# Expert outputs added by indirect DMAs onto the output, and expert weights split in pieces during attention

## The chip, the cores and the metric

One core of one Trainium2 chip runs the whole program. The metric is the device time of the kernel in microseconds, lower is better. Engines that matter: TensorE (PE, with its weight loads PEld), VectorE (DVE), ScalarE (ACT), GpSimd (POOL), SyncE (SP, here only an issuer of DMAs) and the 16 DMA engines.

## The reference, cut to what matters

32 images of 3x96x96 are cut into 36 patches of 768 values, embedded to 256, given two extra tokens, and so make 32 x 38 = 1216 tokens. One layer of attention (16 heads of 64, causal inside an image) and one layer of a mixture of 8 experts, two experts a token, follow; all in float32.

```python
h = _L0_tok_ref(x, W, b, class_token, pos_emb)
h = jnp.concatenate([cls_tok (broadcast), h], axis=1)
h = h + _L0_attn_ref(_layernorm(h), w_q, w_k, w_v, w_u, b_u)
h = h + _L0_ffn_ref(_layernorm(h), W_router, W_gate, b_gate, W_up, b_up, W_out, b_out)

# _L0_ffn_ref(residual, ...)
router_probs = softmax(residual @ W_router)
top_k_probs, top_k_idx = top_k(router_probs, 2)
top_k_probs = top_k_probs / (sum(top_k_probs) + 1e-08)
expert_weights = top_k_probs scattered to 8 columns
hidden = silu(residual @ W_gate[e] + b_gate[e]) * (residual @ W_up[e] + b_up[e])
expert_out = hidden @ W_out[e] + b_out[e]
output = sum over e of expert_weights[:, e] * expert_out[e]
```

Each expert has W_gate and W_up of 256x512 and W_out of 512x256.

## The kernel before, in words

Matrix products are taken in three parts (`three`, L887 to L891): each float32 operand is held as a rounded high part and the low rest, and hi*hi, hi*lo and lo*hi are summed in PSUM. So every weight matrix must be split: the high part by a copy, the low part by a subtraction, before TensorE can use it.

The tokens are worked in four groups of 8 images (304 tokens, three sub-blocks of 114, 114 and 76). A list of steps, written out by `turn_steps` (L299 to L379), is the order of each engine in a turn: step number t issues the scores `S` of head group t, the transposes `PT` of t - 2, the product with V (`AV`) of t - 3, and between them the embedding of the next group, the projection, the routing of the last group (`choose`, `place`) and so on. Every engine walks the same list in order and does its part of each entry. A first turn only embeds; `LOOP` is run three times (`Fori`) and `LAST` once. In the looped turn SyncE loads the images of the group after next (`load_x`, L541). In the looped turns GpSimd scatters the normalised rows of the group before to `Xs`, a table in DRAM with a region per expert (`scatter`, L649), with positions computed on VectorE in `place` (L1232). The residual stays in SBUF in `H`, 12 blocks.

After the last group the counts per expert are known (`tab`). The rows of each expert are padded to blocks of 128. There are 23 blocks in this run (L605 loads rows 23 times). `clear_tails` (L505) writes zero rows behind each expert's rows. Then every engine runs, for each expert, a loop over its blocks: SyncE loads the rows `xs` of a block from `Xs` (L605), as soon as the transposes of the block before are done; TensorE does gate and up of block j, the row transposes of block j + 1 (L1103), the output product of block j - 1 (`outputs`, L1106) and the hidden transposes of block j (L1127). VectorE adds biases, multiplies gate and up into `hid` (L1462), takes low parts, and adds the output bias into `ysb` (L1452); ScalarE does Silu and high parts and stores `ysb` to `Ys` in DRAM (`store_y`, L860).

The weights of experts 0 and 1 are loaded raw by SyncE near the end of the third looped turn and split in `LAST`. Those of experts 2 to 7 are loaded raw by GpSimd (`load_expert`, L484) on its own DMA queue into `raws`, two experts ahead; when an expert ends, ScalarE makes the high parts of gate and up (L841), VectorE that of W_out (L1441), and GpSimd the three low parts (L672).

At the end GpSimd gathers for each token block its row of the first and of the second expert from `Ys` (L733, 12 gathers each); VectorE multiplies each by its routing weight and adds it to `H` (L1491), and SyncE stores the 12 blocks to the output (L613).

## Time and profile before

| | us |
|---|---|
| median of 3 runs | 529.67 (528.95 to 531.72) |
| the profiled execution: time | 529.05 |
| the profiled execution: span, first to last instruction | 527.0 |
| attention, three looped turns | 60.6 to 279.9, some 73 each |
| last turn | 279.9 to 344 |
| routing of the last group, no block yet | 344 to 362.4 |
| 23 expert blocks | 362.4 to 494.8 |
| gathers, weighted adds, stores | 494.8 to 527.0 |

Busy over the span: TensorE 423.2 us (80%), VectorE 282.8, ScalarE 207.0, GpSimd 170.9. Mean granted TensorE clock 0.919. HBM read 32.48 MB, written 12.22 MB.

In the rows further down, times count from the start of the span. An instruction row of the timeline has start, duration, engine, line, operation, output<-inputs, count, and in brackets the idle time before it with what ended it. A row of an engine with a q (SPq) is an issuing instruction; a row of SPq that merges several issues spans from the first to the last. Durations of matmuls overlap, as they are pipelined.

### The profile page before, as it was taken

The page shows a single profiled execution, that of the slowest core. Times are in us where ns is not written, and L with a number is a line of the kernel's source. Part 1 is how long each engine was busy: PE and PEld are TensorE (multiplying, and loading weights), DVE is VectorE, ACT ScalarE, POOL GpSimd, SP SyncE. Part 2 cuts the span into 40 slices and gives each one's busy share as a digit, 9 for nine tenths or more (in the row PEclk, how much of TensorE's full clock was granted, in tenths as well). Part 3 has the DMA queues.
Part 4 walks back from the last instruction along what each step waited for, and adds up shares of the span by engine and source line. Part 5 has one row for each costly group of instructions (what it writes and reads, how often), then busy time and mean ns, then how long its engine had stood idle before and what let it go on. Part 6 is the DMA issues. An engine that isn't in the chain of part 4 may idle for free.

```text
span 527.0 us, 10139 instructions
## 1 busy us (share of the span) xinstructions
PE 423.2 (80%) x3032; PEld 371.0 (70%) x3032; DVE 282.8 (54%) x837; ACT 207.0 (39%) x533; POOL 170.9 (32%) x153
## 2 busy tenths in 40 slices
PE   1543999999999999999999998614999999799300
PEld 1533888998889898889988888513887887688300
DVE  2647056563176652474731656560777775677432
ACT  0530566333665334654334557110344342342100
POOL 3045004120004210041200055434075195552873
PEclk9975999999999999999999997955999999999855
DMA  6791012000021000010510012036545557332333
GB/s 211 249 318 53 0 38 66 16 2 1 0 67 48 0 0 0 0 31 16 191 48 1 1 49 82 0 130 207 180 121 170 181 163 242 87 84 67 88 100 111
DMA packets 30016, 45.07 MB, mean 86 GB/s; under 512 B 5988, under 2 KB 21111, under 8 KB 29847
## 3 DMA queue, kind: packets, MB, share of 16 engines
q1 hardware_dynamic: 16022, 22.46, 13.0%
q0 software_dynamic: 7776, 15.09, 9.5%
q10 hardware_dynamic: 6192, 7.21, 4.9%
q8 instruction: 12, 0.20, 0.2%
q14 instruction: 14, 0.11, 0.1%
HBM read 32.48 MB, written 12.22 MB: 85 GB/s over the span
## 4 chain that ended last, share of the span: by engine, by line
PE 57%; issue 13%; DVE 8%; DMA 7%; POOL 6%; SPq 4%; ACT 3%; ACTq 0%; POOLq 0%; DVEq 0%
PE bank L889 12%; PE bank L891 11%; PE bank L890 10%; PE bank L975 8%; PE bank L999 5%; POOL raws L733 5%; PE bank L986 3%; DMA PP<-in_L_attn_w_u_dram 3%; PE bank L1127 2%; DVE Wkl L1167 2%; PE bank L970 2%; DMA Ys<-ysb 2%; DMA xs<-Xs 1%; DVE hid L1462 1%; PE bank L1011 1%
## 5 line engine op out<-in xcount | busy, mean ns | idle before, releaser
L655 POOL DMA_INDIRECT Xs<-xn,pos_i x30 | 33.9, 1130 | 138.6 <-DVE pos_i L1248 131.0
L1339 DVE TENSOR_REDUCE rowmax<-bank 114x4 f32<-114x456 f32 (+1 forms) x48 | 27.6, 576 | 62.6 <-PE bank L975 60.7
L803 ACT ACTIVATE PP<-bank,nmax 114x114 f32<-114x114 f32 (+1 forms) x192 | 50.4, 356 | 7.8 <-DVE nmax L1343 5.6
L975 PE MATMUL bank<-KT,QT 64*114 64x114 f32 (+1 forms) x384 | 45.8, 259 | 0.0
L975 PEld LDWEIGHTS bank<-KT,QT 64*114 64x114 f32 (+1 forms) x384 | 37.8, 165 | 10.7 <-issue 10.7
L999 PE MATMUL bank<-V,PP 114*114 114x65 f32 (+1 forms) x384 | 41.7, 253 | 0.0
L999 PEld LDWEIGHTS bank<-V,PP 114*114 114x114 f32 (+1 forms) x384 | 39.4, 173 | 0.0
L672 POOL TENSOR_TENSOR Wgl<-raws,Wgh 128x1024 fp32r<-128x1024 f32 x8 | 19.1, 2391 | 56.5 <-ACT Wgh L841 51.9
L733 POOL DMA_INDIRECT raws<-Ys,posy_i x24 | 29.0, 1209 | 16.5 <-issue 16.5
L791 ACT ACTIVATE V<-bank 114x512 f32<-114x512 f32 (+1 forms) x24 | 14.3, 596 | 47.3 <-PE bank L891 47.3
L813 ACT ACTIVATE PP<-bank 114x456 f32<-114x456 f32 (+1 forms) x48 | 24.4, 509 | 19.4 <-PE bank L986 19.3
L889 PE MATMUL bank<-Woh,hTh 128*128 (+1 forms) x96 | 29.3, 305 | 1.9 <-DVE hTl L1466 1.9
L889 PE MATMUL bank<-Wuh,OTh 128*114 128x256 f32 (+1 forms) x96 | 28.0, 292 | 1.9 <-DVE OTl L1172 1.9
L858 ACT ACTIVATE hTh<-bank 128x512 fp32r<-128x512 f32 x23 | 13.8, 598 | 39.1 <-PE bank L1127 39.1
L682 POOL TENSOR_TENSOR rstd<-veps,minus_half 114x1 f32<-114x1 f32 (+1 forms) x12 | 6.7, 555 | 67.7 <-DVE veps L1270 67.7
L889 PE MATMUL bank<-xTh,Wkh 128*128 128x304 f32 x64 | 20.8, 325 | 8.7 <-DVE Wkl L1167 8.7
L890 PE MATMUL bank<-Wul,OTh 128*114 128x256 f32 (+1 forms) x96 | 27.3, 284 | 0.0
L891 PE MATMUL bank<-Wuh,OTl 128*114 128x256 f32 (+1 forms) x96 | 27.3, 284 | 0.0
L890 PE MATMUL bank<-Wol,hTh 128*128 (+1 forms) x96 | 27.2, 284 | 0.0
L854 ACT ACTIVATE gact<-gsum 128x512 f32<-128x512 f32 x23 | 14.4, 627 | 32.5 <-DVE gsum L1457 32.5
L891 PE MATMUL bank<-Woh,hTl 128*128 (+1 forms) x96 | 27.1, 282 | 0.0
L986 PE MATMUL bank<-ident,PP 114*114 114x114 f32 (+1 forms) x192 | 25.5, 255 | 0.0
(200 smaller groups left out, 1263.9 us busy)
## 6 DMA issues: line engine op xcount, KB each, us to landing
X<-in_x_dram SPq DMA_DIRECT2D x25, 144.0 KB, 3.0
Ys<-zero SPq DMA_DIRECT2D x1, 3584.0 KB, 17.3
raws<-in_L_ffn_W_gate_dram POOLq DMA_DIRECT2D x6, 512.0 KB, 4.4
raws<-in_L_ffn_W_up_dram POOLq DMA_DIRECT2D x6, 512.0 KB, 5.2
raws<-in_L_ffn_W_out_dram POOLq DMA_DIRECT2D x6, 512.0 KB, 6.5
Ys<-ysb ACTq DMA_DIRECT2D x24, 128.0 KB, 1.8
xs<-Xs SPq DMA_DIRECT2D x23, 128.0 KB, 2.1
bgu<-in_L_ffn_b_gate_dram ACTq DMA_DIRECT2D x6, 256.0 KB, 3.9
```

The source lines that it names most:

```text
L655: pool.indirect_dma_start(out=Xs, out_offset=bass.IndirectOffsetOnAxis(ap=pos_i[0:NS[s], k, s:s + 1], axis=0), in_=xn2[0:NS[s], s, :], in_ ...
L672: pool.tensor_tensor(lo, raw[k][:, j * 1024:(j + 1) * 1024], hi.bitcast(F32), ALU.subtract).then_inc(s_wlo, 1)
L733: pool.indirect_dma_start(out=gath[k][0:n, b, :], out_offset=None, in_=Ys, in_offset=bass.IndirectOffsetOnAxis(ap=posy_i[0:n, b // NSUB, k ...
L803: ins = act.activation(Pr[0:n, r, h * n:(h + 1) * n], T.bank_of(("S", i))[0:n, h * n:(h + 1) * n], ACT.Exp, bias=nmax[0:n, r, h:h + 1], sc ...
L813: act.activation(PT[0:n, r, 0:4 * n], T.bank_of(use)[0:n, 0:4 * n], ACT.Copy).then_inc(s_tpact, 1)
L889: pe.matmul(dst, a_hi, b_hi, start=first, stop=False)
L890: pe.matmul(dst, a_hi, b_lo, start=False, stop=False)
L891: return pe.matmul(dst, a_lo, b_hi, start=False, stop=last)
L975: ins = pe.matmul(dst[0:n, h * n:(h + 1) * n], QT[r, half * 4 + h, t], KT[r, half * 4 + h, t], start=False, stop=(h == 3))
L986: ins = pe.transpose(T.bank_of(use)[0:n, h * n:(h + 1) * n], Pr[0:n, r, h * n:(h + 1) * n], ident[0:n, 0:n])
L999: ins = pe.matmul(T.bank_of(use)[0:n, h * (HD + 1):(h + 1) * (HD + 1)], PT[0:n, r, h * n:(h + 1) * n], V[0:n, s, (half * 4 + h) * 2 + par, :],
L1339: dve.tensor_reduce(rowmax[0:n, r, :], T.bank_of(use)[0:n, 0:4 * n].rearrange("p (h k) -> p h k", h=4), AX.X, ALU.max).then_inc(s_rm, 1)
```

## The change

The tables and the routing:

- A row of `Xs` grows from 256 to 272 columns (`ROW`): after the 256 values come the 8 routing weights of the token and its row number in the output, as an integer. `choose` part 4, moved from step 6 to step 4 of the turn, writes them into `xn2`; part 5 goes. Tail rows come from `pads`, whose ids start at 1216, beyond the output.
- In attention, when a block of `H` has its attention sum, SyncE stores it to the output (`store_rows`), 12 stores in all. `Ys`, `posy` and all that made them go, with the zero fill of `Ys`.

The experts' outputs:

- SyncE loads beside the rows of block j the 16 extra columns into `iw` (128 rows of 64 bytes).
- The routing weight goes into `hid` (a scalar operand per row) and, for the output bias, into `ysb`. `ysb` becomes a ring of four.
- GpSimd, for each block, copies the ids and the finished `ysb` and issues one indirect DMA of 128 rows with `compute_op=ALU.add` onto the output, after the one before has landed. Ids out of bounds are skipped. The number of these DMAs is rounded up to even.
- The final gathers, weighted adds and stores go.

The weights of experts 2 to 7:

- In each looped turn steps 0 to 11 end with a `piece`: a 128x512 part of one expert's raw weights. SyncE loads it to `praw` (256 KB, two buffers), ScalarE makes the high part, VectorE the low part (`phl`, one buffer), SyncE stores both (512 KB) to `WS` in DRAM. 36 pieces make six experts.
- In the expert stage SyncE loads them from `WS` in three DMAs of 1 MB per expert (`load_weights`), expert 2 before the first rows, expert e + 2 after the row loads of expert e, for e of 1 to 5, into three buffers. ScalarE, VectorE and GpSimd split nothing there.

```diff
+            def piece(g, t):
+                n = g * PIECES + t
+                store_piece(sp, n)
+                if n + 2 < (GROUPS - 1) * PIECES:
+                    load_piece(sp, n + 2)
...
+            for g in range(GROUPS - 1):
+                for t in range(4):
+                    piece(g, t)
+                if g < GROUPS - 2:
+                    sp.wait_ge(s_xr, (g + 1) * CHANNELS + CHANNELS)
+                    load_x(g + 2)
+                for t in range(4, 10):
+                    piece(g, t)
+                store_rows(LOOP, g, 0)
...
+        def store_piece(eng, n):
+            e, i = 2 + n // NPIECE, n % NPIECE
+            eng.wait_ge(s_plo, n + 1)
+            eng.dma_start(WS[e, :, :, i * PIECE:(i + 1) * PIECE].rearrange("a p n -> p a n"), phl[:].bitcast(F32)).then_inc(s_pst, 16)
...
+        def load_weights(eng, e):
+            k = e % 3
+            for i, done in enumerate((s_wg[k], s_wp[k])):
+                eng.dma_start(Wgp[k][:, :, i * 1024:(i + 1) * 1024].bitcast(F32),
+                              WS[e, :, :, i * 1024:(i + 1) * 1024].rearrange("a p n -> p a n")).then_inc(done, 16)
+            eng.dma_start(Wo[:, e, :, :].bitcast(F32), WS[e, :, :, 2048:3072].rearrange("a p n -> p a n")).then_inc(s_wo[k], 16)
...
+                    if kind == "piece":
+                        wait_first(act, s_pr[i % 2], g * (PIECES * 8) + (i // 2 + 1) * 16)
+                        if i:
+                            act.wait_ge(s_pst, g * (PIECES * 16) + i * 16)
+                        elif T is LOOP:
+                            act.wait_ge(s_pst, g * (PIECES * 16))
+                        act.activation(phl[:, 0, :], praw[:, i % 2, :], ACT.Copy).then_inc(s_phi, 1)
...
+                    if kind == "piece":
+                        dve.wait_ge(s_phi, g * PIECES + i + 1)
+                        dve.tensor_tensor(phl[:, 1, :], praw[:, i % 2, :], phl[:, 0, :].bitcast(F32), ALU.subtract
+                                          ).then_inc(s_plo, 1)
...
                     sp.wait_ge(s_bT, j + 1)
-                    sp.dma_start(xs[:], Xs[bass.ds(row, P), :]).then_inc(s_xs, 16)
+                    sp.dma_start(xs[:], Xs[bass.ds(row, P), 0:EMB]).then_inc(s_xs, 16)
+                    sp.wait_ge(s_iw, j * 16 + 16)
+                    sp.wait_ge(s_pads, 1)
+                    sp.dma_start(iw[:, bass.ds(j + 1, 1), :].rearrange("p a n -> p (a n)"),
+                                 Xs[bass.ds(row, P), EMB:ROW]).then_inc(s_iw, 16)
+                if 1 <= e < EXPERTS - 2:
+                    sp.wait_ge(s_u, at[e])
+                    load_weights(sp, e + 2)
...
+            def scatter_add(j, k, earlier):   
+                wait_first(pool, s_iw, j * 16 + 32)
+                pool.tensor_copy(idx[k][:], iw[:, bass.ds(j + 1, 1), EXPERTS:EXPERTS + 1].rearrange("p a n -> p (a n)")
+                                 .bitcast(U32)).then_inc(s_idx, 1)
+                wait_first(pool, s_ysb, j + 2)
+                pool.tensor_copy(res[k][:], ring(j + 1)).then_inc(s_res, 1)
+                wait_first(pool, s_idx, j + 1)
+                wait_first(pool, s_res, j + 2 + NRING)
+                if earlier is not None:
+                    wait_first(pool, s_sct[1 - k], earlier)
+                pool.indirect_dma_start(out=outd, out_offset=bass.IndirectOffsetOnAxis(ap=idx[k][:, 0:1], axis=0),
+                                        in_=res[k][:], in_offset=None, bounds_check=TOKENS - 1, oob_is_err=False,
+                                        compute_op=ALU.add).then_inc(s_sct[k], 16)
...
+                dve.scalar_tensor_tensor(out=hid[:], in0=gact[:],
+                                         scalar=iw[:, bass.ds(j + 1, 1), e:e + 1].rearrange("p a n -> p (a n)"),
+                                         in1=usum[:], op0=ALU.mult, op1=ALU.mult).then_inc(s_hid, 1)
```

## Rows read from the trace of the kernel before

**Rows 1.** Busy time by stage: engines' us (count), clock, DMA share, GB/s

```profile
133.80:206.90 73.10, 71.47 (x582) 64.15 (x581) 37.72 (x143) 35.90 (x111) 12.24 (x15) 1.00 0.07 21
...
362.40:494.80 132.40, 123.22 (x704) 103.56 (x704) 88.63 (x147) 48.08 (x82) 67.36 (x44) 0.97 0.48 146
```

**Rows 2.** Chain of waits, its last piece: start, us, what

```profile
518.80 4.43 DMA raws<-Ys,posy_i
```

**Rows 3.** Timeline, the last `ysb`

```profile
494.39 0.42 DVE L1452 TENSOR_TENSOR ysb<-bank,bo 128x256 f32<-128x256 f32 x1 [2.15 <-DMA Ys<-ysb]
```

**Rows 4.** Timeline of TensorE, hidden transposes of blocks 0, 7, 9 and 22

```profile
371.58 0.38 PE L1127 MATMUL bank<-ident,hid 128*128 128x128 f32 x2
...
408.55 0.33 PE L1127 MATMUL bank<-ident,hid 128*128 128x128 f32 x1
...
418.68 0.33 PE L1127 MATMUL bank<-ident,hid 128*128 128x128 f32 x1
...
490.22 0.33 PE L1127 MATMUL bank<-ident,hid 128*128 128x128 f32 x1
```

**Rows 5.** Line L1462: duration min/median/max in ns, first and last start

```profile
L1462 DVE TENSOR_TENSOR hid<-gact,usum x23: 691/717/1460, 370.6 to 489.5; 128x512 f32<-128x512 f32 x23
```

**Rows 6.** Groups by line: busy, mean ns, idle before

```profile
L688 POOL TENSOR_TENSOR H<-H,bu 114x256 f32 (+1 forms) x9 | 6.5, 727 | 10.0 <-DVE xn L1326 10.0
```

**Rows 7.** DMA issues: count, KB each, median us from issue to landing

```profile
Ys<-ysb ACTq DMA_DIRECT2D x24, 128.0 KB, 1.8
...
PP<-in_L_attn_w_u_dram SPq DMA_DIRECT2D x1, 1024.0 KB, 15.9
...
Xs<-xn,pos_i POOLq DMA_INDIRECT x30, 3.4
...
Wr<-in_L_ffn_W_router_dram SPq DMA_DIRECT2D x1, 8.0 KB, 15.5
```

**Rows 8.** Landing of DMAs on tile `raws`, 470 to 527 (the gathers)

```profile
DMA to landing us min/median/max: 3.5/3.9/5.5
```

**Rows 9.** Landing of the raw expert weight loads, line L486, 512 KB each

```profile
DMA to landing us min/median/max: 3.7/5.5/8.2
```

**Rows 10.** Landing of the row loads, tile `xs`, 128 KB each

```profile
DMA to landing us min/median/max: 1.9/2.1/5.6
```

**Rows 11.** Timeline, row transposes and the next row load

```profile
422.03 0.38 PE L1103 MATMUL bank<-ident,xs 128*128 128x128 f32 x2
...
422.62 0.33 SPq L605 DMA_DIRECT2D xs<-Xs  x1
```

**Rows 12.** Stretches with large loads; the last column is GB/s

```profile
28.20:31.90 3.70, 1.95 (x16) 1.52 (x14) 1.32 (x5) 1.96 (x2) 1.90 (x3) 1.00 0.89 285
...
255.30:265.20 9.90, 9.63 (x105) 9.21 (x103) 6.44 (x22) 4.32 (x14) 2.19 (x4) 1.00 0.89 311
258.00:261.00 3.00, 2.73 (x28) 2.59 (x29) 2.53 (x10) 1.29 (x6) 0.93 (x2) 1.00 1.06 392
```

**Rows 13.** Timeline of the second looped turn, steps 2 to 8

```profile
143.75 0.40 PE L970 MATMUL bank<-mask,identb 114*114 114x456 bf16 x1 [0.30 <-ACT KT L787]
...
145.15 0.30 DVE L1310 TENSOR_TENSOR pTl<-bank,pTh 128x144 fp32r<-128x144 f32 x1
...
163.39 0.59 ACT L791 ACTIVATE V<-bank 76x512 f32<-76x512 f32 x1 [1.57 <-PE bank L891]
...
163.88 0.54 ACT L813 ACTIVATE PP<-bank 114x456 f32<-114x456 f32 x1
...
164.73 0.29 PE L970 MATMUL bank<-mask,identb 76*76 76x304 bf16 x1
...
166.09 0.32 PE L999 MATMUL bank<-V,PP 114*114 114x65 f32 x2
```

**Rows 14.** Timeline of SyncE's issues, the same turn

```profile
146.99 5.14 SPq L544 DMA_DIRECT2D X<-in_x_dram  x6
```

More of the change, by code:

```diff
@@ L369, in turn_steps @@
                     add("rank", 0)
-                if t in (6, 7):
-                    add("choose", t - 2)
                 if t == 7:
@@ L377, in turn_steps @@
                     add("split", split_at.index(t))
+                if t < PIECES and following:
+                    add("piece", t)
             add("route", 2)
@@ L589, in _ @@
                 load_bias(sp, e, e)
+            for i in range(1, NSUB):
+                store_rows(LAST, GROUPS - 1, i)
             sp.wait_ge(s_mmdve, END["dve"])
@@ L725, in _ @@
[L725 to L736 removed]
+            pool.wait_ge(s_tab, 1)
@@ L1195, in step @@
                         wait_first(dve, s_ro, done[0])
-                h = [hot[:, bass.ds(turn, 1), k].rearrange("p a s e -> p (a s) e") for k in range(2)]
+                h = [hot[:, k] for k in range(2)]
                 if part == 0:
@@ L1221, in choose @@
                 if part == 4:
-                    step(dve.tensor_tensor(sm[:], tpr[:, :, 0], tpr[:, :, 1], ALU.add))
-                    step(dve.tensor_scalar(sm[:], sm[:], 1e-8, None, ALU.add))
+                    step(dve.scalar_tensor_tensor(out=sm[:], in0=tpr[:, :, 0], scalar=1e-8, in1=tpr[:, :, 1],
+                                                  op0=ALU.add, op1=ALU.add))
                     step(dve.reciprocal(ri[:], sm[:]))
-                    step(dve.tensor_tensor(pw[:], pr[:], bc3(ri[:]), ALU.mult))
-                if part == 5:
-                    for k in range(2):
-                        step(dve.tensor_tensor(tmp8[:], h[k], pw[:], ALU.mult))
-                        step(dve.tensor_reduce(wst[:, bass.ds(turn, 1), k].rearrange("p a s -> p (a s)"),
-                                               tmp8[:], AX.X, ALU.add))
+                    step(dve.tensor_tensor(weights, pr[:], bc3(ri[:]), ALU.mult), False)
+                    step(dve.tensor_copy(row_ids, idu[:]), False)
+                    step(dve.tensor_scalar(idu[:], idu[:], live_ids[:, 0:1], None, ALU.add))
             def place(turn, src, final=False):
@@ L1256, in place @@
                 step(dve.memset(live[:], 1.0))
+                step(dve.memset(live_ids[:], float(GT)))
             def reorder(c):
@@ L1394, in _ @@
             turn(LAST, GROUPS - 1)
-            for part in range(4):
+            for part in range(5):
                 choose(GROUPS, part)
```

284 lines of the change are left out of this document (139 added, 145 removed).

## The prediction

> **What bounds the kernel now.** I read the busy time by stage first. In a looped attention turn (the second of three alike) TensorE is busy 71.5 of 73.1 us, so whatever makes it wait there is paid in full [rows 1]. In the expert stage (362.4 to 494.8) it is busy 123.2 of 132.4. In the last 32.2 us it does nothing: the chain of waits ends with the gathers of GpSimd, 24 of them, the last issued at 518.80 with 4.43 us to its end [rows 2]. The last expert output, `ysb`, is written at 494.39 + 0.42 = 494.81 [rows 3]. That tail is what the change takes away.
>
> In the expert stage I took the hidden transposes (L1127) as the beat. Two undisturbed blocks take 10.13 us (408.55 to 418.68), one 5.07; block 0 has its beat at 371.58 and block 22 at 490.22, so 22 intervals take 118.64 us where 22 x 5.07 = 111.5 would do [rows 4]. The 7.1 us between fall to blocks that follow weight splits. `hid` on VectorE takes 0.69 to 0.72 us undisturbed and up to 1.46 beside a split [rows 5].
>
> The profiled execution has a span of 527.0 and a time of 529.05, so 2.05 us lie outside the span; the median of the runs is 529.67, 0.6 higher. I sum over the span and add 2.05 and 0.6.
>
> **The tail.** Removed: 24 gathers, 24 weighted adds, 12 final stores. Added after the last `ysb` at 494.81: a GpSimd copy of 128x256 (0.73 is what an add of 114x256 takes there [rows 6]; I take 0.6), then the accumulating indirect DMA of block 22, and, since the block count 23 is odd, a 24th one whose rows are all out of bounds and which waits for the one before. No accumulating DMA is in the trace. From below, the indirect scatters to `Xs` land 3.4 us after issue [rows 7]; from above, the gathers' slowest landing is 5.5 [rows 8]. I take 4.0 for the real one, near the scatter, since it writes memory in the same direction, and 3.4 for the empty one. With some 0.3 of register and semaphore steps at each of three places and 0.1 at the ends: 494.8 + 0.1 + 0.6 + 0.3 + 4.0 + 0.3 + 3.4 + 0.1 = 503.6. Gain 23.4 us (bounds 20 and 26). Before the tail these DMAs are one chain beside TensorE, some 4.3 us per block against a beat of 5.07, so they are hidden; the four-deep ring `ysb` gives slack. The stores of H rows to the output in attention issue from SyncE and take nothing from TensorE; their cover is SyncE's idle time there.
>
> **The splits leave the expert stage.** ScalarE, VectorE and GpSimd no longer split weights: minus 7.1 us, the whole excess over the beat. What is late next is `hid`, which is as long as its slack before TensorE's transposes. Its new form has a scalar operand from `iw` at a register address and one more wait, and GpSimd now copies 128x256 in each block. Unseen in the trace; between 0 and 0.3 us per block, I take 0.05 x 23 = 1.2. The earlier part 4 of `choose` and the last `live_ids` add 0.5 us on VectorE ahead of `tab`: plus 0.5. The 7 operations after `tab` that fed `posy` were hidden by SyncE's loads of bounds and leave at no gain. The 3.6 MB zero fill of `Ys` in the setup is behind the last attention weights in its queue: no gain either.
>
> **Weights ahead of rows in SyncE's queue.** This is the first cost that the change adds. Each of `load_weights(3)` to `(7)` puts 3.1 MB on the queue that then carries the next expert's rows `xs`. That a queue delivers in order is seen at the start: 8 KB of `Wr`, issued right behind 1 MB of w_u, took 15.5 us, as that took 15.9 [rows 7]. How long 3.1 MB take is seen at 255.3, where the raw weights of experts 0 and 1 are just as much: 9.9 us at 311 GB/s make 3.08 MB [rows 12], so about 10 us from the first issue. With R the start of the row transposes of a block, `xs` of the expert's last block is issued at R + 0.6 (422.03 and 422.62 [rows 11]), `iw` behind it at R + 1.2, the weights at R + 1.7. The queue is empty at R + 11.7; the next `xs`, 0.35 us of data with the end of its usual 2.1 [rows 10], lands at R + 12.9. TensorE wants it two beats after R, at R + 10.1. Stall 2.8 us, five times: plus 14.0. From below: a queue that lets the small transfer through costs 0. From above: at 285 GB/s, as for the attention weights at 28.2 to 31.9 [rows 12], 3.1 MB take 11 us plus 1 of start, and with the scatter and row traffic of two blocks (some 0.5 MB, 1.5 us) the stall is 6 us, 30 in all. Behind the stalled transposes stand the outputs of the same block and all of the next on TensorE. `load_weights(2)` goes behind `bo` and ahead of the tail fill and the first `xs`: together 4.2 MB, 11 us at 385 GB/s, and the stretch from the end of attention to the first block at 362.4 [rows 1], in which SyncE loads its bounds, is longer: nothing, with 2 us as upper bound.
>
> **Pieces in attention.** The second cost. Twelve pieces per looped turn go in order: ScalarE copies 128x512 (0.55, near the 0.59 of a V copy [rows 13]), VectorE subtracts (0.70, as `hid` [rows 5]), SyncE stores 512 KB, and ScalarE's next copy waits until that store has landed, since `phl` is single. A 128 KB store of `Ys` lands after 1.8 us [rows 7]; 384 KB more at 385 GB/s (392 seen [rows 12]) add 1.0: 2.85 with rounding. With three hops of 0.1: 4.4 us a link. The steps of a turn are shorter: step 2 starts at 143.75 and step 8 at 164.73, 21.0 us for six [rows 13]. Behind the waiting copy on ScalarE are the copies of transposed probabilities that TensorE needs next. In order: the subtraction of piece 1 comes after the `x` operations (145.15 + 0.30 [rows 13]) and ends at 146.2, its store has landed at 149.0, so ScalarE copies piece 2 at 149.1, piece 5 at 162.3, piece 6 at 166.7. After piece 6 ScalarE still has a V copy (0.59) and PT (0.54): 168.4. TensorE wants it at 166.09 [rows 13]: 2.3 us late. From step 8 on the steps hold the embeddings and are longer than a link, so nothing more is late. In the first two turns SyncE also issues six X loads after piece 3, 5.14 us [rows 14], which holds the store of piece 4 by 1.5 and with the drain by 2.2: 4.5 us late. Sum 2.3 + 4.5 + 4.5 = 11.3, plus 11. Added work itself (12 x 0.55 on ScalarE, 12 x 0.70 on VectorE, minus some 2.5 of parts 4 and 5 of `choose`) lies beside TensorE: they are busy 36 and 38 of 73 us [rows 1]. Bounds: 0, if the slack is larger than one step; and 25, with a landing of 3.7 us, the least that 512 KB reads show [rows 9].
> The Trainium skill, "DMA: Bandwidth & Descriptors", section "Anatomy of one DMA — SWDGE (gpsimd) path", fits a DMA's time as about 2.0 us plus bytes over 436 GB/s. By it the store would land after 3.2 us instead of 2.85 (an estimate from that page). For the 128 KB store of `Ys` it gives 2.3, where the trace has 1.8, so here the trace does not agree.
>
> **Sum.** 503.6 - 7.1 + 1.2 + 0.5 + 14.0 + 11.0 = 523.2; with 2.05 and 0.6: **526 us**.
>
> **Rivals.**
> 1. Both queue waits are mostly hidden. The small row loads get past the weights, or TensorE's true slack is one block more; ScalarE runs further ahead than I think. For it: the row loads landed within 5.6 us even beside weight loads on another queue [rows 10]. Against it: `Wr`. Both costs at nothing give 526 - 25 = 501; half of them 513. I put it at 509. Chance 0.23.
> 2. The other side: rows behind weights cost more than their share. Place: the row transposes of each expert's last block; the price is 5 x (stall). It decides, against all gains, from a stall of 2.8 + (532.3 - 526) / 5 = 4.1 us. At 285 GB/s with 0.4 us of other traffic the stall is 5.1 and the time 526 + 11.5 = 537.5. For it: scatter, `iw` and bias loads share the engines in those stretches. Against it: 311 and 392 GB/s with large reads. Chance 0.20.
> 3. The accumulating DMAs are slower than the blocks. They read and write, one after the other. From the first at about 377.5, 24 of them reach the end of my span (523.2) at 6.1 us each; below that nothing changes, at 6.6 they end at 536 and the time is 538.5. For it: the slowest gather, 5.5. Chance 0.08.
> 4. A store of 512 KB lands later than its size asks for: 3.2 us, a third of the way from 2.85 to the 3.7 and more of the reads [rows 9]. A link is then 4.75 us, and piece 6 comes 1.4 to 1.7 us later in each of three turns: 526 + 5 = 531. For it: half of those reads took over 5.5; against it: the 1.8 of the small stores. Chance 0.07. The fit of the Trainium skill, cited above, gives the same 3.2.
> My own forecast has 0.42, within 517 to 535.
>
> **How the numbers follow.** A measurement of this kernel tells some 0.5%, 2.6 us, from no change: faster is below 527.0, slower above 532.3. Forecast: of its 0.42, 0.23 faster, 0.13 same, 0.06 slower. Rival 1: 0.23 faster. Rivals 2 and 3: 0.28 slower. Rival 4: 0.05 same, 0.02 slower. Faster 0.46, same 0.18, slower 0.36. The range 507 to 541 leaves out the lower part of rival 1 and the upper ends of 2 and 3; the forecast's own is 517 to 535.
>
> **What would show it.** The last `ysb` to the end of the span: about 9 us. A beat of 5.07 to 5.2 without idle ahead of L1127. Idle time of TensorE ahead of the row transposes, ended by the DMA of `xs`, five times, about 2.8 us each: 0 or 5 decides for rival 1 or 2. Looped turns of about 77, 77 and 75 us instead of 73, with ScalarE idle until the store of `WS`. The accumulating DMAs 5 to 6 us apart, waiting for `ysb` and not for each other. The prediction is wrong if the turns stay at 73 us, if the row transposes never wait, or if GpSimd's chain runs on long after the last `ysb`.

## The result, and the profile after

The changed kernel takes 563.57 us (median of 4, 560.58 to 566.74) against 529.45 (4 runs) beside it: a ratio of 1.0636, 95% interval 1.057 to 1.0702. It is slower. 526.0 was forecast, with 541 as the upper end of the range, so the prediction was wrong in sign and in size. Executions of a program fall at times into a slower state; all times compared here are from executions outside it. The profiled execution has a span of 561.5 us (527.0 before). By stage, from the timelines of TensorE and VectorE:

| stage | before | after | difference | forecast |
|---|---|---|---|---|
| start to the first score step | 60.3 | 63.0 | +2.7 | 0 |
| three looped turns | 219.3 | 246.7 | +27.4 | +11 |
| last turn and routing, to the first hidden transposes | 92.0 | 93.6 | +1.6 | +0.5 |
| 22 intervals of hidden transposes | 118.6 | 139.6 | +21.0 | +8.1 |
| last hidden transposes to the last `ysb` | 4.6 | 4.6 | 0 | 0 |
| tail | 32.2 | 14.0 | -18.2 | -23.4 |

Windows of the kernel after: bounds and length, busy us (count) of TensorE, its weight loads, VectorE, ScalarE and GpSimd, granted clock, DMA share, GB/s. Three turns, a piece of the second, the blocks, and two pieces of them:

```profile
63.00:145.70 82.70, 77.27 (x582) 68.43 (x580) 44.64 (x153) 43.36 (x122) 13.02 (x15) 0.94 0.43 138
145.70:227.50 81.80, 76.55 (x581) 68.04 (x580) 44.71 (x153) 43.34 (x122) 12.59 (x15) 0.94 0.42 138
227.50:309.70 82.20, 77.59 (x581) 69.25 (x580) 44.76 (x153) 43.38 (x122) 12.57 (x15) 0.92 0.49 159
...
164.90:175.20 10.30, 9.64 (x40) 8.29 (x41) 7.43 (x32) 4.30 (x12) 1.12 (x1) 0.50 0.67 216
...
403.28:542.88 139.60, 121.00 (x661) 101.14 (x661) 80.25 (x133) 35.51 (x66) 45.66 (x63) 0.94 0.60 173
422.00:430.00 8.00, 6.20 (x35) 4.78 (x33) 5.27 (x9) 2.24 (x4) 2.15 (x3) 1.00 0.96 373
431.10:434.50 3.40, 3.40 (x17) 3.35 (x17) 0.42 (x1) 0.39 (x1) 0.92 (x2) 0.51 0.53 80
```

A turn is some 9 us longer than in [rows 1], and TensorE is also 5 to 6 us busier with the same instructions: its granted clock is no longer 1.00. Each turn spends 10 to 14 us at half the clock, 1.2 instead of 2.4 GHz. In the second turn this begins with the wait that ends at 165.56 in the timeline. Timeline of the second turn (start, us, instruction, idle time before it and what ended it):

```profile
161.27 0.63 ACT L863 ACTIVATE phl<-praw 128x512 fp32r<-128x512 f32 x1 [0.87 <-DMA WS<-phl]
161.93 0.69 DVE L1359 TENSOR_TENSOR phl<-praw,phl 128x512 fp32r<-128x512 f32 x1 [1.27 <-ACT phl L863]
162.54 0.62 DVE L1419 TENSOR_REDUCE rowmax<-bank 114x4 f32<-114x456 f32 x1
164.97 0.31 DVE L1388 TENSOR_TENSOR pTl<-bank,pTh 128x144 fp32r<-128x144 f32 x1 [0.40 <-DVE A L1297]
...
165.56 1.01 PE L1064 MATMUL bank<-ident,PP 114*114 114x114 f32 x4 [1.63 <-DVE pTl L1390]
```

The link is there as forecast: a store issued at 158.25, the copy behind it at 161.27 (3.0 us for the landing, 2.85 forecast), the next store at 162.65, 4.40 us later. But the delay reaches TensorE by way of VectorE, which stands 1.27 us for `phl` and then has its row maximum, `choose` and `pTl` to do in order.

In the blocks TensorE waits for `xs` five times. Timeline, what SyncE issued ahead of the first of these waits, and the five row transposes:

```profile
419.29 1.15 SPq L525 DMA_DIRECT2D Wgp<-WS  x2
420.50 0.45 SPq L527 DMA_DIRECT2D Wo<-WS  x1
423.40 0.36 SPq L684 DMA_DIRECT2D xs<-Xs  x1
...
430.96 0.55 PE L1181 MATMUL bank<-ident,xs 128*128 128x128 f32 x2 [2.60 <-DMA xs<-Xs]
455.80 0.44 PE L1181 MATMUL bank<-ident,xs 128*128 128x128 f32 x2 [1.88 <-DMA xs<-Xs]
471.89 0.69 PE L1181 MATMUL bank<-ident,xs 128*128 128x128 f32 x2 [5.53 <-DMA xs<-Xs]
492.40 0.55 PE L1181 MATMUL bank<-ident,xs 128*128 128x128 f32 x2 [3.07 <-DMA xs<-Xs]
512.85 0.53 PE L1181 MATMUL bank<-ident,xs 128*128 128x128 f32 x2 [2.89 <-DMA xs<-Xs]
```

The chain of waits, two of the row loads (start, us until landed):

```profile
423.40 7.51 DMA xs<-Xs
461.41 10.44 DMA xs<-Xs
```

The five waits make 15.97 us. Without such a wait a block takes 5.35 to 5.52 us (one 5.19), 5.41 in the mean, where [rows 4] gave 5.07, and `hid` is longer than in [rows 5]. Behind the first wait the clock is at half for 3.4 us (431.10:434.50 above). The lines of `hid`, of the adding DMA and of the end (count: ns min/median/max, first and last start), with GpSimd's idle time (us, times) for one adding DMA before the next:

```profile
L1530 DVE SCALAR_TENSOR_TENSOR hid<-gact,iw,usum x23: 750/750/753, 402.5 to 542.1; 128x512 f32<-128x512 f32 x23
L809 POOL DMA_INDIRECT out_dram<-res,idx x24: 1554/1554/1612, 410.7 to 554.0; - x24
...
  DMA out_dram<-res,idx: 33.9, 11
...
L84 POOLq DRAIN  x1: 4482/4482/4482, 556.8 to 556.8; - x1
```

The tail in the timeline, adding DMAs of the 23rd block and the empty one:

```profile
550.12 1.55 POOL L809 DMA_INDIRECT out_dram<-res,idx  x1 [1.91 <-DMA out_dram<-res,idx]
553.96 1.55 POOL L809 DMA_INDIRECT out_dram<-res,idx  x1 [1.75 <-DMA out_dram<-res,idx]
```

### The profile page after: what moved, and what is told of

Read it like the earlier page. It is cut to its first block, busy times and chain, and to the rows that moved or that the text cites. A ratio compares the mean times of both kernels' runs of the same rounds, so it can differ in the third digit from the quotient of the medians.

```text
span 561.5 us, 10649 instructions
## 1 busy us (share of the span) xinstructions
PE 447.5 (80%) x3032; PEld 389.4 (69%) x3032; DVE 286.2 (51%) x826; ACT 218.7 (39%) x557; POOL 137.9 (25%) x168
## 4 chain that ended last, share of the span: by engine, by line
PE 40%; DMA 20%; issue 13%; DVE 12%; SPq 6%; ACT 4%; POOL 2%; DVEq 2%; POOLq 0%; ACTq 0%
PE bank L967 10%; PE bank L969 8%; PE bank L968 8%; DMA WS<-phl 8%; DMA xs<-Xs 8%; PE bank L1053 4%; DMA PP<-in_L_attn_w_u_dram 3%; PE bank L1077 2%; SPq L594 2%; PE bank L1206 2%; DVE Wkl L1245 2%; DVE hid L1530 2%; DVE phl L1359 2%; DVE usum L1526 2%; PE bank L1064 1%
## 5 line engine op out<-in xcount | busy, mean ns | idle before, releaser
L809 POOL DMA_INDIRECT out_dram<-res,idx x24 | 37.4, 1557 | 47.4 <-DMA out_dram<-res,idx 33.9
L1359 DVE TENSOR_TENSOR phl<-praw,phl 128x512 fp32r<-128x512 f32 x36 | 25.9, 720 | 42.4 <-ACT phl L863 42.4
L1419 DVE TENSOR_REDUCE rowmax<-bank 114x4 f32<-114x456 f32 (+1 forms) x48 | 27.5, 572 | 35.2 <-PE bank L1053 35.1
L1077 PE MATMUL bank<-V,PP 114*114 114x65 f32 (+1 forms) x384 | 44.3, 263 | 0.7 <-ACT PP L908 0.7
L1077 PEld LDWEIGHTS bank<-V,PP 114*114 114x114 f32 (+1 forms) x384 | 42.0, 183 | 1.1 <-ACT PP L908 1.1
L967 PE MATMUL bank<-Wgp,bTh 128*128 128x512 f32 x92 | 39.0, 423 | 1.0 <-DVE bTl L1508 1.0
L969 PE MATMUL bank<-Wgp,bTl 128*128 128x512 f32 x92 | 36.9, 401 | 0.0
L968 PE MATMUL bank<-Wgp,bTh 128*128 128x512 f32 x92 | 36.8, 400 | 0.0
L863 ACT ACTIVATE phl<-praw 128x512 fp32r<-128x512 f32 x36 | 22.7, 632 | 31.7 <-DMA WS<-phl 31.6
L1181 PE MATMUL bank<-ident,xs 128*128 128x128 f32 x48 | 10.3, 298 | 30.9 <-DMA xs<-Xs 30.9
L967 PE MATMUL bank<-Wo,hTh 128*128 (+1 forms) x96 | 31.5, 328 | 1.5 <-DVE hTl L1536 1.5
L1181 PEld LDWEIGHTS bank<-ident,xs 128*128 128x128 f32 x48 | 6.4, 145 | 35.5 <-DMA xs<-Xs 33.1
L968 PE MATMUL bank<-Wo,hTh 128*128 (+1 forms) x96 | 29.3, 305 | 0.0
```

The costliest lines, as they stand in the source:

```text
L809: pool.indirect_dma_start(out=outd, out_offset=bass.IndirectOffsetOnAxis(ap=idx[k][:, 0:1], axis=0), in_=res[k][:], in_offset=None, bounds ...
L967: pe.matmul(dst, a_hi, b_hi, start=first, stop=False)
L968: pe.matmul(dst, a_hi, b_lo, start=False, stop=False)
L969: return pe.matmul(dst, a_lo, b_hi, start=False, stop=last)
L1077: ins = pe.matmul(T.bank_of(use)[0:n, h * (HD + 1):(h + 1) * (HD + 1)], PT[0:n, r, h * n:(h + 1) * n], V[0:n, s, (half * 4 + h) * 2 + par, :],
L1359: dve.tensor_tensor(phl[:, 1, :], praw[:, i % 2, :], phl[:, 0, :].bitcast(F32), ALU.subtract).then_inc(s_plo, 1)
```

## The experiments

Each kernel ran in at least 4 runs beside the kernel before, whose medians were 529.9 to 530.7 us.

**1. Two stores in flight** (`e1_two_stores`).

```
-        praw = a("praw", [P, 2, PIECE]);  phl = a("phl", [P, 2, PIECE], F32R)
+        slots = a("slots", [P, 5, PIECE])      # 2 high halves; 3 raw pieces, each overwritten by its low half
-                            act.wait_ge(s_pst, g * (PIECES * 16) + i * 16)
+                            act.wait_ge(s_pst[i % 2], g * (PIECES * 8) + i // 2 * 16)
```

> All of the change stays; only the buffers of the pieces differ: five slots of 512 instead of four (two for the high halves, three for raw pieces, the low half is written over the raw one), so a piece waits for the store of the piece before the last, not of the last. Theory (the link through one pair of buffers, 4.4 us from one piece to the next, stalls TensorE in the short steps, and the clock falls after the stalls): the three looped turns go from 82.2 us each to 75 to 76 (73.1 before, plus what 0.63 us of ScalarE and 0.72 us of VectorE a step leave), so 19 to 22 us less in all, about 542 us. Rival (the work of the pieces itself, 1.35 us a step on ScalarE and VectorE, and their traffic of 140 to 160 GB/s slow every step): turns stay at 80 or more, over 557 us.

554.09 us, ratio 1.045 (1.04 to 1.05). The three turns:

```profile
62.70:142.10 79.40, 74.86 (x582) 66.64 (x580) 44.42 (x153) 42.88 (x122) 12.78 (x15) 0.96 0.44 144
142.10:222.90 80.80, 76.27 (x581) 67.90 (x580) 44.53 (x153) 42.80 (x122) 13.01 (x15) 0.94 0.43 140
222.90:300.70 77.80, 73.30 (x582) 65.11 (x580) 44.52 (x153) 42.53 (x122) 13.22 (x15) 0.98 0.51 168
```

Timeline, the longest wait of the second turn:

```profile
170.00 0.48 PE L977 MATMUL bank<-ident,Xr 112*128 112x112 f32 x3 [1.51 <-DVE pTl L1392]
```

A third of the turns' loss goes with the link (9 of 27 us). Two thirds stay with no piece waiting for a store: TensorE still waits for VectorE, 0.66, 1.51 and 1.01 us in the second turn. The waits over 0.6 us in the three turns still add to 9.6 us, against 10.4 after the change. What fell is TensorE's busy time, from 231.4 to 224.4 us, as the clock is at half for less long. Turns of 78 to 81 us lie between the theory and its rival.

**2. Weights on another queue** (`e2_weights_own_queue`).

```
-                if 1 <= e < EXPERTS - 2:            # SyncE
-                    sp.wait_ge(s_u, at[e]);  load_weights(sp, e + 2)
+                if 1 <= e < EXPERTS - 2:            # ScalarE, behind its blocks of the same expert
+                    act.wait_ge(s_u, at[e]);  load_weights(act, e + 2)
```

> The three loads of each of the experts 3 to 7 are issued by ScalarE, at the end of the same expert as before, instead of SyncE, whose queue also carries the rows. Theory (rows stand behind up to 3 MB in one queue: landings of 6.8 to 10.4 us at five places): rows land in under 4.5 us, the five waits of 1.9 to 5.5 us (16.0 us in all) shrink below 1 us each and the clock no longer falls after them; first to last hidden transposes 139.6 us become 122 to 126, about 546 us. Rival (memory bandwidth or the DMA engines themselves are taken by the 3 MB, whatever the queue): rows still land in 6 us or more, the blocks keep at least 135 us, over 557 us.

565.2 us, ratio 1.0673 (1.0613 to 1.0733); blocks 140.0 us. Timeline, ScalarE's last weight load of one expert and the wait that followed:

```profile
434.02 1.01 ACTq L527 DMA_DIRECT2D Wo<-WS  x1
...
442.84 0.69 PE L1181 MATMUL bank<-ident,xs 128*128 128x128 f32 x2 [2.27 <-DMA xs<-Xs]
```

Its row load in the chain of waits:

```profile
435.47 7.33 DMA xs<-Xs
```

Rows on SyncE's queue, weights on ScalarE's, and the row load still takes 7.33 us. The order within a queue, from which the prediction worked out these waits, is not needed for them; the rival holds. The five waits for rows shrink from 16.0 to 11.7 us, but two waits for weights (1.3 and 0.7 us) come in their place. The Trainium skill says why in "DMA: Bandwidth & Descriptors", section "Issuing engines are not separate DMA queues": transfers started by any engine run on the same 16 DMA engines and interleave. This trace agrees, with 7.33 us against 7.51.

**3. No empty adding DMA** (`e3_no_empty_add`).

```
-            scatter_add(0, 0, None);  scatter_add(1, 1, 16)
-            with pool.Fori(1, pairs) as p:                 # pairs = (blocks + 1) >> 1
+            with pool.Fori(0, ahead) as j:                 # ahead = 1 or 2, by the parity of blocks
+                scatter_add(j + 1, 0, None);  wait_first(pool, s_sct[0], j * 16 + 16)
+            ...                                            # then (blocks - 1) >> 1 pairs
```

> The accumulating DMAs run 1 or 2 ahead of the pairs by the parity of the number of blocks, so that no 24th, empty one follows the 23rd. Theory (the empty one costs its wait, 0.87 us of registers, 1.55 us of issue and its own landing behind the last real one): the end comes 5 to 6 us sooner, about 556 to 558 us. Rival (the end is set by the completion of the real ones, the empty one lands beside it): less than 1.5 us.

560.39 us, ratio 1.0604 (1.0541 to 1.0667), 3.2 us less than the change, with intervals that overlap; the tail of its profile is 10.2 us instead of 14.0. Timeline, the last adding DMA:

```profile
548.60 1.55 POOL L809 DMA_INDIRECT out_dram<-res,idx  x1 [1.88 <-DMA out_dram<-res,idx]
```

The line of the end:

```profile
L84 POOLq DRAIN  x1: 4401/4401/4401, 551.5 to 551.5; - x1
```

The empty one cost its issue-to-issue time, 3.8 us (550.12 to 553.96 in the tail above): less than the 5 to 6 of the theory, more than the 1.5 of its rival. What follows the last landing did not shrink: GpSimd's last instruction, a drain of 4.4 us.

**4. Plain product** (`e4_plain_product`).

```
-                dve.scalar_tensor_tensor(out=hid[:], in0=gact[:], scalar=iw[...], in1=usum[:], ...)
+                dve.tensor_tensor(hid[:], gact[:], usum[:], ALU.mult)
```

> Leaves the routing weight out of the product silu(gate) * up, which is again a plain product of two tensors that waits for no row weights (the bias of the output keeps its weight). Theory (the beat of a block, 5.36 to 5.45 us instead of 5.07, comes from the product's longer form and its place on the way to TensorE): 23 times 0.2 to 0.3 us, 5 to 7 us less, about 557 us. Rival (the form costs 0.04 us a block; the rest of the 0.33 us comes from GpSimd's copies and the accumulating DMAs beside it): 0 to 2 us less.

560.46 us, ratio 1.0559 (1.0512 to 1.0606), 3.1 us less than the change, between the theory and its rival. Without the routing weight the output is not that of the layer. Against the words above, the edit keeps VectorE's wait for the row weights: only the form of the product differs. The line `hid`, and TensorE's idle time (us, times) before the hidden transposes, 9.9 us in 34 after the change:

```profile
L1530 DVE TENSOR_TENSOR hid<-gact,usum x23: 691/692/693, 400.4 to 539.9; 128x512 f32<-128x512 f32 x23
...
  DVE hid L1530: 3.4, 19
```

Undisturbed blocks take 5.16 to 5.27 us instead of 5.35 to 5.52. So the product's form costs 0.06 us itself and some 0.2 us a block in all, a little over half of the excess over 5.07. All the blocks together take 139.5 us, as before the edit, as the waits for rows happen to add to 17.3 us in this execution. In experiments 10 and 12 the bias is plain too and `hid` no longer waits for row weights, and most undisturbed blocks are back at 5.05 to 5.15.

**5 and 6. Pieces out of the short steps** (`e5_pieces_moved`, one pair of buffers; `e6_moved_two_stores`, five slots).

```
-                if t < PIECES and following:
-                    add("piece", t)
+                if following:                       # PIECE_AT: 5: (0,1,8,9,10,12,13,14,15,16,17,18)
+                    add("piece", *(n for n, at in enumerate(PIECE_AT) if at == t))
+                                                    #           6: (0,1,8,8,9,14,15,15,16,17,18,18)
```

> Buffers as in the change; only the places of the 12 pieces of a turn differ: steps 0, 1, 8, 9, 10 and 12 to 18 instead of 0 to 11, one a step, none in the short steps 2 to 7, where VectorE is busy nearly all the time without them. Theory (VectorE and ScalarE have no room for 0.70 and 0.63 us in those steps; TensorE waits 3 to 4 us a turn for them, and its clock then falls for 10 us, which costs 5 us more): the three turns go from 82.2 us each to 73.5 to 75, 22 to 26 us less in all, about 539 us. Rival (the link of 4.4 us through one pair of buffers is what stalls, wherever the pieces stand, as the tail steps are 3.4 us each): turns of 79 or more, over 553 us.

> The five slots of the run with two stores, and the pieces at steps 0, 1, 8 (two), 9, 14, 15 (two), 16, 17 and 18 (two). Theory (room on VectorE and ScalarE, and no link): turns of 73.1 to 74.5 us, about 538 us. Rival (the link alone, or the DMA traffic of 140 to 160 GB/s, holds the turns up): no better than the run with two stores alone, 79 us a turn, 554 us.

591.1 us (1.1161, 1.1113 to 1.121) and 570.25 us (1.0775, 1.0722 to 1.0828): both worse than the change. Windows of the second turn of experiment 6, up to step 11 and behind it:

```profile
145.90:195.00 49.10, 48.62 (x388) 43.08 (x387) 29.40 (x112) 29.68 (x90) 9.47 (x10) 1.00 0.34 112
195.00:230.20 35.20, 25.50 (x196) 22.77 (x194) 14.99 (x42) 12.73 (x32) 3.10 (x5) 0.86 0.49 167
```

Timeline, two rows of the later part:

```profile
212.83 0.63 ACT L871 ACTIVATE slots<-slots 128x512 fp32r<-128x512 f32 x1 [3.21 <-DMA slots<-in_L_ffn_W_gate_dram]
218.88 0.35 PE L1005 MATMUL bank<-ident,xn 76*128 76x76 f32 x2 [4.09 <-DVE xn L1469]
```

Half the theory held: up to the start of step 11 the turn takes 49.1 us, against 48.9 before the change, so without pieces the short steps are whole again. The stretch behind grew from 24.2 to 35.2 us. There ScalarE stands for the load of a piece (3.21 us), and behind it wait the projection, the norm and the transposes, which depend on one another. A piece must not stand in the order of ScalarE or VectorE ahead of anything that TensorE needs soon, and in the places tried that was so everywhere.

**7. Weights in halves** (`e7_weights_in_halves`).

```
+                if 2 <= e < EXPERTS - 1:
+                    load_rows(first, e * REGION);  load_second(sp, e + 1)     # up, half of Wo
                 with sp.Fori(first, at[e + 1]) as j:
                     ...
-                    load_weights(sp, e + 2)
+                    load_first(sp, e + 2)                                     # gate, half of Wo
```

> The 3 MB of an expert's weights go in two halves of 1.5 MB, on the same queue: one behind the last row block of an expert, the other behind the first row block of the next. Theory (the 3 MB take 7.7 us from 2 us after their issue, at about 400 GB/s, and a row block issued 5.4 us after them, on whichever queue, lands when they are through; up to 4.9 us of landing are hidden, and 1.5 MB are through 0.3 us after the next issue): all row blocks land in under 4.9 us, no wait of TensorE for rows, no fall of the clock; first to last hidden transposes 139.6 us become 119 to 121, about 543 us. Rival (it is the traffic beside the rows, weights, biases, accumulating DMAs together, that holds them): the waits stay above 8 us in sum, 550 us or more.

551.51 us, ratio 1.0425 (1.0368 to 1.0482). Window of the blocks:

```profile
405.80:527.10 121.30, 115.45 (x661) 95.44 (x661) 80.16 (x133) 35.51 (x66) 44.87 (x61) 1.00 0.70 199
```

Timeline, the only wait for rows over 0.3 us:

```profile
465.69 0.44 PE L1200 MATMUL bank<-ident,xs 128*128 128x128 f32 x2 [2.28 <-DMA xs<-Xs]
```

The same bytes in smaller bursts: 139.6 us become 121.3, and the clock is 1.00 throughout. The theory holds for the blocks. The edit does two things at once, it halves the burst and lets one row load go ahead of the second half; which of them does more was not tried. The median fell by 12 us, not by 18: in this execution the tail is 15.2 us (14.0 after the change), the turns are 1.8 us longer and the routing 1.2.

**8, 9 and 10. Combinations, and pieces by time** (`e8_all_four`: 6, 7 and 3; `e9_pieces_where_room`: five slots, steps 0, 1, 2, 3, 8, 8, 9, 9, 10, 12, 14, 16; `e10_all_five`: 9, 7, 3 and the weight on GpSimd).

```
+                pool.tensor_tensor(res[k][:], ring(m), wsel[...].broadcast_to([P, EMB]), ALU.mult)   # only in 10
```

> Two stores, pieces moved, weights in halves, and no empty accumulating DMA. Theory (each loss has its own place, so the gains add): 563.6 less 24, less 20, less 3.5, about 514 to 518 us, faster than the kernel before the change. Rival (a loss taken away in one place comes back in another, the beat of the blocks or the routing): 525 us or more.

> The five slots, and the pieces of a turn at steps 0, 1, 2, 3, 8 (two), 9 (two), 10, 12, 14 and 16: none in steps 4 to 7, where VectorE has no room, and no more than one in 3 to 4 us behind step 12, where loads of the pieces could not follow before. Theory (both losses of the turns, VectorE's and ScalarE's work in the short steps and the loads and stores that a piece waits for, need the pieces spread by time): turns of 73.5 to 75.5 us, no fall of the clock in them, 20 to 26 us less than the change in all, about 540 us. Rival (pieces cost their 1.3 us of ScalarE and VectorE in turn wherever they stand): 77 us a turn or more, 550 us.

> Pieces as in the run with room, weights in halves, no empty accumulating DMA, and the routing weight taken off VectorE: ScalarE copies the block's column of weights, GpSimd's copy of the output becomes a product with it, and the product silu(gate) * up and the addition of the bias are plain again. Theory (losses add): setup and routing 3 us over the kernel before the change, turns 3 us over it, blocks 118 to 120 us against 118.6, the end 22 us under it: 512 to 517 us. Rival (GpSimd's product of 128 x 256 and the accumulating DMAs are then the slowest of a block, or the gains overlap): 522 us or more.

554.05 us (1.0452, 1.041 to 1.0493), 566.64 us (1.0712, 1.0646 to 1.0778) and, for experiment 10, 548.73 and 555.02 us, too few to give an interval. In 8 the blocks keep their gain (120.8 us) and the turns do not (83.7 to 85.7 us), as its rival had it. In 9 TensorE waits again behind step 11, in every turn at the same three places (1.7, 1.1 and 2.7 us), and turns take 80.5 to 84.5 us: theory fallen, rival right. In 10 the blocks take 118.8 us, but GpSimd's product takes 1.14 us where the copy took 0.43, the last adding DMA is issued 13 us behind the last `ysb`, and the tail is 20.6 us. Its rival holds too.

**11. Pieces on GpSimd** (`e11_pieces_on_gpsimd`).

```
+                    if kind == "piece":                                    # in GpSimd's steps
+                        pool.tensor_copy(hi.bitcast(F32R), raw_i).then_inc(s_phi, 1)
+                        pool.tensor_tensor(raw_i.bitcast(F32R), raw_i, hi, ALU.subtract).then_inc(s_plo, 1)
```

> Five slots; both halves of a piece are made by GpSimd, which does nothing in steps 0 to 5, instead of ScalarE and VectorE, at steps 0 (two), 1 (two), 2, 3 (two), 4, 5 and 8 (three). The same bytes move. Theory (a turn is stretched because each piece stands in the order of ScalarE and VectorE, in front of work that TensorE is about to need, and because its clock falls after such a wait): turns of 73.1 to 75 us with no wait of TensorE over 0.5 us, 22 to 26 us less than the change in all, about 539 us. Rival (the DMA traffic of 140 to 160 GB/s beside, or GpSimd's reads beside VectorE's, slows the turns): 78 us a turn or more, over 551 us.

544.85 us, ratio 1.028 (1.022 to 1.0339). Window of the first turn:

```profile
61.70:134.80 73.10, 71.51 (x582) 64.16 (x580) 38.94 (x141) 36.01 (x110) 31.58 (x35) 1.00 0.42 133
```

It takes 73.1 us with its 12 pieces in it, as long as without any, beside 133 GB/s where the changed kernel's first turn had 138. So neither the traffic nor the splitting as such stretches a turn; splitting in ScalarE's and VectorE's order does. The second and third turn take 78.5 and 75.8. Timeline of the second, GpSimd and VectorE:

```profile
149.80 1.27 POOL L788 TENSOR_TENSOR slots<-slots 128x512 fp32r<-128x512 f32 x1 [0.18 <-POOL slots L786]
152.37 1.26 POOL L788 TENSOR_TENSOR slots<-slots 128x512 fp32r<-128x512 f32 x1 [0.18 <-POOL slots L786]
...
149.94 1.16 DVE L1430 TENSOR_SCALAR nmax<-rowmax 114x4 f32<-114x4 f32 x1
152.47 1.20 DVE L1308 TENSOR_TENSOR A<-hot 128x24 fp32r<-128x24 f32 x1
```

Two short operations, 0.17 and 0.18 us elsewhere, start inside GpSimd's subtractions and end 0.03 and 0.04 us behind them (151.10 and 151.07; 153.67 and 153.63). TensorE then waits 1.61 us, and its clock is at half for 6.8. The Trainium skill, "SBUF — State Buffer", section "SBUF: two separate sides", describes this: VectorE and GpSimd share a pair of ports under an exclusive lock. Against a VectorE operation in a two-port mode or, if GpSimd reads SBUF, with two inputs in SBUF, the later of the two blocks until the other is through. `A<-hot` has two inputs in SBUF, and its row agrees; the row of `nmax` agrees too, but the trace does not show in which mode it ran.

**12. Everything, with GpSimd and ScalarE** (`e12_all_gpsimd`).

```
+                act.activation(y, y, ACT.Copy, scale=iw[...][:, bass.ds(j * (ROW - EMB) + e, 1)])
```

> Pieces on GpSimd as in the run beside, weights in halves, no empty accumulating DMA, and the routing weight applied by ScalarE to the output of a block (a copy in place with a scale), so that the product silu(gate) * up and the addition of the bias are plain and GpSimd's copy stays a copy. Theory (losses add): 530 and 2 us of setup, 3 us of turns, 2 us of routing, blocks at 5.1 us a beat 0 us, the end 21 us less: about 516 us. Rival (GpSimd, now in every part, delays the scatters of rows, the reciprocal roots or the adding DMAs): 525 us or more.

533.37 us, ratio 1.0074 (1.0057 to 1.0091). Windows of blocks and tail:

```profile
385.28:501.22 115.94, 112.84 (x660) 95.19 (x661) 78.21 (x133) 46.26 (x88) 39.72 (x55) 1.00 0.72 206
505.69:529.40 23.71, 0.00 (x0) 0.00 (x0) 0.00 (x0) 0.51 (x1) 7.84 (x10) 0.58 0.18 20
```

The group of the adding DMAs (busy, mean ns, idle before them and what ended it):

```profile
L844 POOL DMA_INDIRECT out_dram<-res,idx x23 | 35.9, 1563 | 75.7 <-DMA out_dram<-res,idx 54.4 <-DMA iw<-Xs 19.5 <-POOL res L839 1.8
```

The blocks are 2.7 us faster than before the change, and the tail is 13.5 us longer than in experiment 3. The adding DMAs go out one every 4.6 to 9.0 us, 22 intervals in 128.2 us, longer than the 115.9 of the blocks.

**13. GpSimd with the pieces spread** (`e13_gpsimd_spread`).

```
+PIECE_AT = (0, 0, 1, 1, 5, 8, 8, 8, 14, 14, 18, 18)     # experiments 11 and 12: (0,0,1,1,2,3,3,4,5,8,8,8)
```

> As the last run, but the pieces of a turn on GpSimd stand at steps 0 (two), 1 (two), 5, 8 (three), 14 (two) and 18 (two), so that few subtractions of 1.28 us run beside VectorE in steps 2 to 7, and the routing weight is applied by VectorE again as in the change. Weights in halves, no empty adding DMA. Theory (a short VectorE operation that starts while GpSimd subtracts ends only with it: 1.16, 0.61 and 1.20 us instead of 0.17, 0.28 and 0.18, which made TensorE wait 1.61 us and its clock fall): three turns of 73.1 to 74.5 us; blocks 121 us, the end 11.5 to 13 us: 513 to 519 us, faster than the kernel before the change. Rival (the second and third turns are long for another reason, traffic of the rows that are scattered or stored): turns of 76 us or more, 522 us or more.

519.2 us (6 runs, 517.69 to 523.78), ratio 0.9813 (0.9772 to 0.9853). Windows of the three turns and the blocks:

```profile
61.80:135.70 73.90, 71.70 (x581) 64.27 (x580) 38.23 (x141) 36.05 (x110) 27.49 (x31) 1.00 0.34 110
135.70:209.50 73.80, 71.62 (x581) 64.15 (x580) 38.58 (x141) 36.11 (x110) 34.89 (x39) 1.00 0.47 152
209.50:283.40 73.90, 71.73 (x582) 64.10 (x580) 39.00 (x141) 36.25 (x110) 34.87 (x39) 1.00 0.55 182
378.25:499.13 120.88, 115.36 (x660) 95.35 (x661) 79.91 (x133) 35.53 (x66) 44.85 (x61) 1.00 0.71 199
```

In the turns only the places of GpSimd's pieces differ from experiment 12, and the second and third turn go from 79.6 and 77.8 us to 73.8 and 73.9, at a clock of 1.00, with 152 and 182 GB/s moving beside them (138 and 159 after the change). This version is faster than both kernels: 1.9% under the kernel before, its whole interval below 1, and 44 us under the change.

**14. Two adding DMAs in flight** (`e14_two_targets`, on 12).

```
-                        out=outd, ...            # waits for the adding DMA before it
+                        out=(outd, other)[k], ...   # waits for the one two before it
```

> The run with everything on GpSimd, but every second adding DMA goes to another tensor (so half of the experts' rows are missing from the output) and waits only for the DMA two before it, so two are in flight. Theory (each adding DMA waits for the landing of the last and 0.87 us more; 22 such steps of 4.6 to 9 us took 128.2 us against 115.9 us of blocks, so the chain bounds this part): the chain keeps up with the blocks, the end falls from 23.7 to 10 to 13 us, about 521 us. Rival (the end is long because each landing there takes longer, whatever waits): the end stays above 18 us.

519.52 us, ratio 0.9761 (0.9702 to 0.9819). Window of the tail:

```profile
508.06:518.20 10.14, 0.00 (x0) 0.00 (x0) 0.00 (x1) 0.51 (x1) 2.71 (x4) 0.73 0.13 13
```

23.7 us become 10.1 with the blocks at 118.2: the chain of adding DMAs, each behind the landing of the last, bounded the expert part of experiment 12. Half of the experts' rows are missing from this kernel's output, and two adds that may touch the same row can't simply overlap, so this is a measurement and not a version.

## Why the prediction was wrong, step by step

- **The tail: mechanism right, 5.2 us too optimistic.** -18.2 for -23.4. Landings were as taken or shorter (3.0 and 2.7 us in the tail for 4.0 and 3.4; 4.1 the median of all). Three things were missed. The real last add waits 1.9 us for the one before it, where 0.3 was put. Registers take 0.86 us between a landing and the next issue. And GpSimd's drain of 4.48 us now stands behind everything, the largest of the three and a term that the sum did not have. Before the change a drain of 21.1 us ran beside the output work, so nothing in the bounds asked for it. "Waiting for `ysb` and not for each other" was wrong in 11 of 24 cases, beside the weight loads above all; the chain caught up each time.
- **Splits leave the expert stage: right.** No interval but those with a wait for rows is over 5.52 us, so the 7.1 us went.
- **`hid`: the term was mis-sized.** 1.2 us forecast, about 0.33 us a block, 7 us in all, measured, a little over the upper bound of 0.3. Somewhat over half is the product's form (experiment 4). The rest left in 10 and 12, where the bias is plain and the wait for row weights is gone; which of them it was stays open.
- **Weights ahead of rows: size of the waits right, mechanism wrong.** 5 x 2.8 forecast, 15.97 measured (1.88 to 5.53). With the weights on another queue a row load still takes 7.3 us (2), so it is not the queue's order but the burst: 3.1 MB on the shared DMA engines. 1.5 MB at a time nearly removes it (7). The 15.5 us of `Wr`, from which the order was read, fit either account.
- **Pieces in attention: the sum of waits came out by luck.** Waits of TensorE over 0.6 us in the three turns add to 10.4 us; 11.3 was forecast. By turn they are 3.6, 3.7 and 3.1 us, where 4.5, 4.5 and 2.3 were forecast. They stand at steps 4 and 8 and behind the start of step 11 (165.56, 186.63 and 207.37 in the second turn), the first and last behind VectorE. None follows the X loads (167.95 to 172.28), and the third turn, which has no X load, has waits of 1.68 and 1.42. "From step 8 on nothing more is late" was wrong. And with the link gone 9.6 us of waits are left (1), so most of them were not the link's. The step that failed is the sentence that the added work "lies beside TensorE", as both engines are busy "36 and 38 of 73 us": it takes a stage's average for the short steps. A window of the kernel before, steps 2 to 8, shows it:

```profile
143.80:164.70 20.90, 20.90 (x163) 17.70 (x164) 14.80 (x66) 13.51 (x44) 5.84 (x6) 1.00 0.20 63
```

VectorE is busy 14.8 of 20.9 us there; six pieces of 0.69 make it 18.9.

- **The clock: not in the sum at all.** Each wait was priced at its length, and work behind it at full clock; the term was put at nothing without a reason. From the windows, (1 - 0.94) x 82.7 + (1 - 0.94) x 81.8 + (1 - 0.92) x 82.2 = 16.5 us of TensorE's time are lost to half clock in the three turns, more than the waits. 10.4 + 16.5 is the measured 27.4 but for 0.5. In the blocks four of the five intervals with a wait are 6.6 us long after the wait is taken off, against 5.4: 4.6 us. With 15.97 of waits, 7.3 of the longer beat and -7.1 for the splits that makes 20.8 of the 21.0. This is the largest miss, 21 us. Rivals 2 and 4 priced longer waits, not slower work behind them.
- **Setup and routing: not explained.** 2.7 us of setup here, 0.4 to 2.6 in the other profiles of the study, and 1.1 us of the last turn and routing above the forecast; no run was made for either.

Rival 2 was nearest in sign, but its price was on the rows alone, and these waited little more than forecast. Rival 1, both waits hidden, and rival 4, a slower store, did not occur: the link was 4.40 us as forecast. The fit of the Trainium skill ("DMA: Bandwidth & Descriptors", section "Anatomy of one DMA — SWDGE (gpsimd) path"), which gave the prediction the same 3.2 us as rival 4, is stated there for DMAs that GpSimd issues. The store here is issued by SyncE and landed after 3.0 us. Rival 3's mechanism, adding DMAs as the bound, did not set the time at beats of 5.4 us. It came in experiments 10 and 12, as soon as the blocks were faster; in 14, with two in flight, 13.6 us of the tail went.

## What to carry to other kernels

Price a wait of TensorE in a busy stretch by what its clock does afterwards too, and judge added work on a helper engine by the busy share of the shortest steps it will stand in, never by the stage's average. Here the work moved out of the expert stage was free only on an engine whose order nobody waited for, and in bursts small enough that the small transfer which everything waited for still got through. When a stage has been made faster, look at once for the serial chain beside it.

## What the runs showed of the hardware

- TensorE's granted clock fell to half behind waits of 1.63, 2.60, 2.89, 3.07 and 5.53 us, for 3.4 to 10.3 us each, and did not fall behind waits of 1.88 us in the blocks or of 0.70 us in experiment 13's turns. It fell behind the wait of 1.42 us in the third turn (288.40) and not behind those of 1.36 and 1.39 at the same place in the first two, and in experiment 12 it fell behind one of 1.20 us. So length alone did not decide it.
- Beside 3 MB of weights in flight the DMA engines were 0.96 busy at 373 GB/s; a 128 KB row load issued in such a stretch landed after 6.8 to 10.4 us on the same queue, and after 6.5 to 8.1 us with the weights on another (experiment 2), instead of 2.1.
- An accumulating indirect DMA of 128 rows of 1 KB took GpSimd 1.55 us to issue. It landed 3.0 to 3.8 us after its start in the quiet tail, 4.1 in the median and up to 8.5 us beside weight loads. In experiment 12 a serial chain of them, with some 0.87 us of registers each, went out one every 4.6 to 9.0 us.
- GpSimd's drain behind its last indirect DMA took 4.4 to 4.5 us in the changed kernel and in every experiment.
- VectorE operations of 0.17 us took up to 1.20 us when they began inside a GpSimd subtraction of 128x512 of 1.27 us.
